# Attention in two passes: a shorter prologue of the first pass, and the first maxima stored ahead of later head loads

## The diff under test

The first pass of all groups becomes one list of 16 x 39 pieces. The first FIRST = 39 + 14 = 53 pieces stand in the prologue (78 before), and the loop takes 39 further ones in each pass until none is left, so that pass 14 now holds 25 pieces and pass 15 still none. The maxima of group gi + 1 are turned at step MAX_AT = 33 of pass gi (step 3 before). SyncE issues the heads of group 1, then the first maxima, then the heads of groups 2 and 3 (before: the heads of groups 1 to 3, then the maxima); the zeroing follows as before.

```diff
+FIRST = NI + 3 * NI // 8
+MAX_AT = -(-4 * NB * (2 * NI - FIRST) // NI) + 2
...
             at = 4 * n + x
-            if gi + 2 < TG:
-                uses += [("item", i, n, x) for i in range(NI * at // (4 * NB), NI * (at + 1) // (4 * NB))]
-            if at == 3 and gi + 1 < TG:
+            begin = FIRST + NI * gi
+            uses += [("item", i, n, x) for i in range(begin + NI * at // (4 * NB), begin + NI * (at + 1) // (4 * NB)) if i < TG * NI]
+            if at == MAX_AT and gi + 1 < TG:
                 uses.append(("max", 0, n, x))
...
-BEGIN = [2 * NI + 1]
+BEGIN = [FIRST + 1]
...
-            for g in range(1, NG):
+            load_heads(sp, dram, keep, 0, 1, dram["zeros"])
+            maxima(0)
+            for g in range(2, NG):
                 load_heads(sp, dram, keep, 0, g, dram["zeros"])
-            maxima(0)
...
-            for n in range(NI):
+            for n in range(FIRST - NI):
                 first_pass(1, n, NI + 1 + n)
...
-                        first_pass(gi + 2, i, use)
+                        first_pass(i // NI, i % NI, use)
...
-            for n in range(NI):
+            for n in range(FIRST - NI):
                 item(1, n, NI + 1 + n)
...
-                                item(gi + 2, i, use)
+                                item(i // NI, i % NI, use)
```

## The computation

```python
def _L1_attn_ref(embeddings, Wq, bq, Wk, bk, Wv, bv, Wo, bo):
    ...
    scores = jnp.einsum('bhqk,bhsk->bhqs', q, k) / jnp.sqrt(jnp.float32(dk))
    causal_mask = jnp.triu(jnp.ones((s, s), dtype=bool), k=1)
    scores = jnp.where(causal_mask, jnp.float32(-1000000000.0), scores)
    weights = jax.nn.softmax(scores, axis=-1)
    ctx = jnp.einsum('bhqs,bhsk->bhqk', weights, v)
    ...
    return concat @ Wo + bo
```

## Baseline

| what | value |
|---|---|
| measured, median of 3 | 1820.29 us |
| profiled execution, its own time | 1815.92 us |
| its span | 1814.2 us |
| granted TensorE clock, mean | 0.885 |
| PE busy | 1338.1 us (74%) |
| DVE busy | 1277.5 us (70%) |
| ACT busy | 884.2 us (49%) |
| POOL busy | 932.1 us (51%) |
| L1851, reductions of the first pass, x624 | 371.3 us |
| L2096, matmuls of the first pass, x768 | 239.3 us |
| L2115, scores of the second pass, x768 | 185.6 us |

### One profiled run, no edit

One profiled execution on the slowest core, in us unless ns is written; L12 is line 12 of the kernel. 1 busy time (PEld: TensorE's weight loads), 2 busy tenths in 40 slices (PEclk: granted clock), 3 DMA queues, 4 the chain that ended last, 5 costly groups with the idle time before them and its releaser, 6 DMA issues. The chain is left out here.

```text
span 1814.2 us, 26068 instructions
## 1 busy us (share of the span) xinstructions
PE 1338.1 (74%) x7237; PEld 716.2 (39%) x7237; DVE 1277.5 (70%) x2564; ACT 884.2 (49%) x1617; POOL 932.1 (51%) x997
## 2 busy tenths in 40 slices
PE   5947777777788669997154899988988997703628
PEld 2313333333333449997032344433433442302524
DVE  6999999999995361244747888888888887151315
ACT  5756665655665425564131366645654665501410
POOL 1579999999991055616441021214532632754750
PEclk9869999999999789999577899989998999855969
DMA  1000000000007137876133311101100103032325
GB/s 52 0 1 0 1 1 1 1 0 1 0 1 314 54 85 200 238 205 178 33 106 110 139 42 43 39 32 48 64 35 32 68 9 95 10 51 57 95 68 196
DMA packets 112248, 122.76 MB, mean 68 GB/s; under 512 B 28275, under 2 KB 87904, under 8 KB 108313
## 3 DMA queue, kind: packets, MB, share of 16 engines
q1 hardware_dynamic: 90616, 99.87, 17.8%
q0 software_dynamic: 10240, 15.79, 3.0%
q10 hardware_dynamic: 11264, 5.60, 1.1%
HBM read 76.68 MB, written 50.52 MB: 70 GB/s over the span
## 5 line engine op out<-in xcount | busy, mean ns | idle before, releaser
L1827 ACT ACTIVATE t_PT<-t_ps_s 128x1024 f32<-128x1024 f32 (+3 forms) x384 | 295.2, 811 | 267.7 <-PE t_ps_s L2115 267.2
L1851 DVE TENSOR_REDUCE t_negm<-t_ps 128x1 f32<-128x512 f32 (+4 forms) x624 | 371.3, 642 | 67.4 <-PE t_ps L2099 38.0
L440 POOL TENSOR_TENSOR s_HC<-s_H,X 128x512 f32<-128x512 f32 x256 | 321.5, 1288 | 25.1 <-DVE s_H L564 19.8
L2096 PE MATMUL t_ps<-heads 128*128 128x512 bf16 (+3 forms) x768 | 239.3, 349 | 60.1 <-DVE t_negm L1851 39.3
L1766 POOL TENSOR_SCALAR_AFFINE_SELECT t_PT<-t_PT 128x512 f32<-128x512 f32 x128 | 83.1, 652 | 333.5 <-ACT t_PT L1827 332.9
L602 PE MATMUL ps_y<-s_HC,ident 128*128 128x512 f32 x512 | 252.5, 617 | 0.3
L2115 PE MATMUL t_ps_s<-heads 128*128 128x512 bf16 (+3 forms) x768 | 185.6, 336 | 7.7 <-DMA heads<-max_parts 3.9
L2130 PE MATMUL t_ps_c<-t_PT,t_VG 128*32 128x512 f32 (+3 forms) x1536 | 172.6, 524 | 6.9 <-POOL t_PT L1766 6.3
L1750 POOL DMA_INDIRECT slots<-X,t_idx_s x128 | 126.8, 991 | 76.2 <-DVE X L2017 43.5
L2096 PEld LDWEIGHTS t_ps<-heads 128*128 128x128 bf16 x768 | 74.4, 100 | 231.0 <-DVE t_negm L1851 168.8
L504 ACT ACTIVATE s_dA<-m_DT,s_A 128x512 f32 (+1 forms) x192 | 127.5, 712 | 60.3 <-DVE s_H L564 60.1
(11 more groups left out here) (329 smaller groups left out, 2576.0 us busy)
## 6 DMA issues: line engine op xcount, KB each, us to landing
f_w<-in_W_dram SPq DMA_DIRECT2D x93, 256.0 KB, 4.3
heads<-qk_parts SPq DMA_DIRECT2D x96, 192.0 KB
token_expert_rows<-k_zero SPq DMA_DIRECT2D x8, 1024.0 KB, 11.0
y_Y<-token_expert_rows SPq DMA_DIRECT2D x8, 1024.0 KB, 13.9
qk_parts<-p_parts SPq DMA_DIRECT2D x48, 128.0 KB, 2.4
f_XS<-expert_rows SPq DMA_DIRECT2D x19, 256.0 KB, 3.6
expert_rows_out<-f_YB ACTq DMA_DIRECT2D x19, 256.0 KB
slots<-X SPq DMA_DIRECT2D x8, 560.0 KB, 5.4
```

The costliest lines, as they stand in the source:

```text
L440: nc.gpsimd.tensor_tensor(HC[:, g % RING, c, :], H[:, g % RING, c, :], C_sb[:, g % RING, :], ALU.mult).then_inc(s_hc, 1)
L1827: nc.scalar.activation(PT[:, n % RP, 2 * p:2 * p + 2, 0:wd], src, ACT.Exp, scale=DK ** -0.5).then_inc(s_exp, 1)
L1851: nc.vector.tensor_reduce(out, ps_1[use % BANKS1][:, 0:h * width].rearrange("p (h k) -> p h k", h=h), AX.X, ALU.max, negate=True).then_inc ...
L2096: mm = nc.tensor.matmul(out[:, u * width:(u + 1) * width], Q[g][:, j + u, qt * P:(qt + 1) * P], K[g][:, j + u, c * CH:c * CH + width], sta ...
```

## Measured

New time over old: 1.0051, so slower.

The changed kernel takes 1825.33 us (median of 14 runs, 1820.32 to 1834.91) against 1815.74 us for the kernel before beside it (14 runs). The ratio is 1.0051, interval 1.0037 to 1.0065: 9.6 us slower. The profiled execution took 1823.5 us, with a span of 1821.8 us at a mean granted clock of 0.88.

What follows compares the result with a forecast made beforehand. The prediction took TensorE to bound the loop and VectorE the prologue; -16 + 12 + 3.5 + 1 summed to about zero, and a little for a milder collision gave 1817 us, range 1807 to 1827.

Steps and rivals of the forecast that it cites:

- The first scores come 16 us earlier: Prologue: with 14 of 39 reductions ahead of the loop, about 8.5 us, scores start near 1005, some 16 us earlier.
- The second maxima are caught behind the heads of groups 2 and 3 and the zeroing, and pass 1 waits 12 us: Start of pass 1: second maxima in place near 1047, pass wants to start at 1035, so it waits about 12 us.
- The zeroing may run partly beside the heads, which makes the collision milder: Transfer queue: partial overlap gives a little back; full overlap on different DMA engines starts pass 1 on time, giving 1808 us.
- Filling pass 14 costs 3 to 4 us: Pass 14: the 25 reductions that left the prologue fill a pass that had none, costing 3 to 4 us.
- 1 us for maxima that come late in other passes: Later passes: maxima turned at step 33 have 9 us for a chain estimated at 8; 1 us added for misses.
- About zero in sum: Whole kernel: -16 + 12 + 3.5 + 1 makes about zero, with a little given for a milder collision.

## Review

### Why the prediction was wrong

The forecast was 1817 us, no change or a little faster, with 1807 to 1827 as the range; slower had been given a chance of 0.12. The measured 1825.33 us lies inside the range, but the kernel lost 9.6 us (ratio 1.0051, interval 1.0037 to 1.0065). That the number falls inside is luck: the forecast stood on a median of 3 runs, 1820.29 us, for the kernel before, and 14 runs give 1815.74. As a difference it said about 3 us faster, and 10 us slower was measured.

**The main cause.** The shorter prologue brings the first scores 18.4 us forward, and the loop behind it then takes 28.9 us longer. The loop's loss has three parts.

1. A wait of 14.24 us at the start of pass 1 (pass 0 is 0.6 us shorter without it), and about 2.6 us of slow clock behind it. With the zeroing of the slots moved ahead of the first maxima, the wait fell to 4.62 us and the kernel from 1825.3 to 1815.6 us.
2. The 25 first-pass pieces that left the prologue for pass 14: 7.6 us in the trace for passes 14 and 15. With the zeroing moved, leaving these pieces out gave 7.1 us more, to 1808.5 us, and making only their reductions on VectorE narrow gave 5.9.
3. About 5 us spread over passes 2 to 13. They are measured, and they are there with the old order of transfers too, but their cause stays open.

The two halves of the change have opposite signs. The order of transfers alone on the kernel before took 1811.9 us (5.2 faster); the 53-piece list and the late turn (step 33) with the old order took 1829.0 us (13 slower). Their sum, 7.8 us slower, is close to the 9.6 of both, though the halves do not act independently: the wait of 14.24 us at pass 1 is there only with both.

**Point by point.**

- *The first scores come 16 us earlier.* Right, and a little more: 18.4 us. In the prologue the last reduction ended at 1018.8 us and the transfer of the maxima, loaded from 1019.31, was the last wait (3.95 us), and both went.
- *The second maxima are caught behind the heads of groups 2 and 3 and the zeroing, and pass 1 waits 12 us.* The mechanism was right: 14.24 us of wait. The maxima were expected in place near 1047 and TensorE went on at 1045.5; pass 1 was ready at 1031.3 and not at 1035, since pass 0 had begun 3 us earlier than expected. So what the wait was longer by, the earlier first scores had gained.
- *The slow clock behind that wait.* This term was not in the sum at all. After the wait the granted clock was 0.53 for 5 us, near the lower level of 1.2 GHz, and pass 1 took 32.2 us (1045.51 to 1077.70) where the kernel before took 29.6. The Trainium skill, *TensorE: Matmul & The Clock Gate*, section *What's actually happening*, says that the throttled state is the default and activity releases it; the trace agrees, 0.50 while TensorE stood idle and 1.00 from 1050.5 on.
- *The zeroing may run partly beside the heads, which makes the collision milder.* It did run beside them, 312 GB/s in the window from 1009, but that did not make the wait milder. From 1037 to 1040 the queue moved 78 GB/s at a DMA share of 0.19. All 58 packets of that stretch are smaller than the 8 KB of a row of heads, so it was zeroing that was left, at the pace of the heads, and the maxima's store came behind it. The Trainium skill, *DMA: Bandwidth & Descriptors*, section *Why a DMA increments its semaphore by 16 and not by 1*, says that a transfer is spread over the largest number of engines up to 16 that divides the slowest dimension of both its source and its destination. For the source of these heads that dimension is 3; 3 of 16 engines would be a share of 0.1875, an estimate from that page's rule, and the trace agrees with its 0.19. The section *Queues, rings and completion order* of the same page says that descriptors on one engine are taken in ring order, which fits the 15.9 us between the issue of the second maxima's store and its end.
- *Filling pass 14 costs 3 to 4 us.* The step that failed by most: leaving the pieces out gave 7.1 us, and in the trace passes 14 and 15 grew by 7.6. The price was the difference between a pass without routing, 29.6 us with its pieces, and the average of passes 14 and 15 without pieces, 26 us. But pass 14 also ranks the rows of the third sequence, and took 29.45 us without any piece. The passes at the same place of the two sequences before it took 40.4 and 42.0 us with 39 pieces; 25/39 of the difference is 7.0 to 8.1 us, an estimate that the trace of the kernel before allowed. In these passes VectorE is the busier engine: busy 9.76 of 10 us from 1524.7 to 1534.7 in the changed kernel, with TensorE busy 5.89 and at a clock of 0.67. With the 25 reductions narrowed to 16 columns and all matmuls kept, 5.9 of the 7.1 us came back by the medians, and 7.0 when each run is taken against the kernel before beside it.
- *1 us for maxima that come late in other passes.* No wait for maxima over 2 us is left in them, and the late turn alone on the kernel before cost nothing in time (ratio 1.0001). But passes 2 to 13 grew by 5.1 us for another reason. Of these, 3.8 us lie in the seven passes that run at a granted clock of 1.00 before and after, so they are no loss of clock: pass 2 grew from 29.62 to 29.95 us and pass 4 from 33.65 to 34.55, each with about 0.3 us more of TensorE's busy time. With the late turn alone they took 29.75 and 34.04 us, so part of it came with the turn and the rest only with the 53-piece list. Why, was not isolated.
- *About zero in sum.* By the trace's last score it is -18.4 + 13.6 + 2.6 + 5.1 + 7.6 = +10.5, where 13.6 is what pass 0 grew by with the wait in it. The prologue and the wait were both missed by about 2 us and cancel. What turned about zero into a loss are the 25 pieces, set at 3.5 and measured at 7.6; the slow clock, set at nothing and measured at 2.6; and the other passes, set at 1 and measured at 5.1.

### What to carry to other kernels

Work moved out of a prologue has to be priced at the engine that is busiest in the stretch where it lands, and at the clock that TensorE will have there, not by the average pass: the passes at the same place of earlier rounds, already in the trace, are the nearer measure. When a store is made earlier, follow what is queued behind it up to the next transfer that something waits for: a turn at step 3 of 48 hid 16 us of queue, a turn at step 33 exposes nearly all of it. The two halves of such a change are worth timing apart; here one gained 5 us and the other lost 13.

### What the hardware showed beside this

Transfers queued behind the heads were not slowed in proportion to their bytes. The maxima's store of 24 KB took 15.9 us to go through, since the last of the queue drained at 78 GB/s with a DMA share of 0.19, while the same queue moved 312 GB/s with a share of 0.79 some 20 us before. What drained so slowly was the zeroing, which moves at about 400 GB/s when no heads are ahead of it. SyncE itself was held as well: issuing the eight zeroing transfers took 18.0 us behind two groups of heads, and 8.1 us behind an emptied queue.
